# A pooling stage with 25 unread products in TensorE's waits and another order of scaling, and the front of a head loop with its rows in another order

## What was changed

In the pooling, ScalarE scales tile 4 ahead of the copy of tile 3's transpose, and copies tile 4's transpose ahead of the first silu. TensorE gets 6, 4, 5, 8 and 2 products of 94x512, each from data that are there already into a bank that is free at the time. In the front of the head loop, VectorE takes the remainder of head 1's rows ahead of the fourth head's row scaling, and the fourth head's (index 3) remainder ahead of the last logit tile of the second four; TensorE transposes that head ahead of that tile; ScalarE and GpSimd take weight pieces and the copies and sums of heads 0 to 2 in another order.

```diff
--- before.py
+++ after.py
@@ -2386,14 +2386,14 @@
             piece(0, 1, 3)
             for h in range(4, 8):
                 m_low(h)
+            piece(0, 2, 0)
             z_(0)
-            piece(0, 2, 0)
-            z_(1)
             piece(0, 2, 1)
             piece(1, 0, 0)
+            z_(1)
             piece(1, 0, 1)
+            piece(1, 0, 2)
             z_(2)
-            piece(1, 0, 2)
             piece(1, 0, 3)
             m_low(8)
             for i in range(FIRST, LAST + 1):
@@ -2459,11 +2459,12 @@
                     piece(0, 0, t)
                 if t == 4:
                     q.act(wsm[:, 6:7], ones[0:L, 0:1], ACT.Silu).then_inc(*f_a.up("silu"))
-                if t:
+                if t in (1, 2, 3):
                     turned(t - 1)
                 normed(t)
+            turned(3)
+            turned(4)
             silu(0)
-            turned(4)
             silu(1)
             q.act(wsm[:, 7:8], ones[0:L, 0:1], ACT.Exp).then_inc(*f_a.up("exp"))
             for h, (lo, hi) in enumerate(hv):
@@ -2575,14 +2576,14 @@
             z_(0)
             softmax_exp(3)
             attT(1)
-            z_(1)
             piece(0, 2, 1)
             piece(1, 0, 0)
             piece(1, 0, 1)
+            z_(1)
             attT(2)
-            z_(2)
             piece(1, 0, 2)
             piece(1, 0, 3)
+            z_(2)
             attT(3)
             m_(8)
             m_high(8)
@@ -2776,16 +2777,16 @@
             values(3)
             z_(0)
             burst(1, (0,))
+            att_lo(1)
             softmax_end(3)
-            att_lo(1)
             burst(1, (1,))
             z_(1)
             burst(1, (2,))
             att_lo(2)
             burst(1, (3,))
             z_(2)
+            att_lo(3)
             burst(1, (4,))
-            att_lo(3)
             m_full(8)
             for i in range(FIRST, LAST + 1):
                 todo = wz_todo(i)
@@ -2907,18 +2908,25 @@
             turn(1)
             pe_rows_mm(q, 1, 4)
             turn(2)
+            q.wait_ge(*gm_v.of(1, "x", 2))
+            pe_busy(q, 2, GUH[:, 0, :], 6)
             turn(3)
+            pe_busy(q, 2, GUH[:, 0, :], 4)
             first(0)
             turn(4)
+            q.wait_ge(*fx_lo.of(2))
+            pe_busy(q, 7, GUH[:, 0, :], 5)
             first(1)
             second(0)
             second(1)
+            pe_busy(q, 7, GUH[:, 0, :], 8)
             q.wait_ge(*pool_a.of("wx", 1))
             q.wait_ge(*pool_v.of("wx", "diag"))
             q.wait_ge(*fx_lo.of(2))
             for t in range(T5):
                 i = q.mm(PS[0:P, 7, L * t:L * t + L], WX[:, P * t:P * t + P], DGW[:, :], True, True)
             i.then_inc(*pool_mm.up("wxt"))
+            pe_busy(q, 5, GUH[:, 0, :], 2)
             q.wait_ge(*fx_lo.of(4))
             for t in range(T5):
                 q.wait_ge(*pool_v.of("w", t))
@@ -3061,8 +3069,8 @@
             attT(2)
             burst(1, (3,))
             z_(2)
+            attT(3)
             burst(1, (4,))
-            attT(3)
             m_(8)
             for i in range(FIRST, LAST + 1):
                 todo = wz_todo(i)
```

## The computation

```python
xn = _l2norm(x, d) * gamma_norm
q = (xn @ Wq_w + Wq_b).reshape(b, s, G, H, DQK)          # 8 x 16 heads of 128
kv = xn @ Wkv_w + Wkv_b
k, v = kv[..., :G * DQK], kv[..., G * DQK:]
w = silu(k @ aw1_w + aw1_b) @ aw2_w + aw2_b              # 625 x 100
w1 = softmax(w, axis=-1) / s
w2 = softmax(w, axis=-2) / L
w = (w1 + w2) / 2
kc = einsum('bsd,bsl->bld', k, w)                        # pooled keys and values, 100 rows
vc = einsum('bsd,bsl->bld', v, w)
qk = einsum('bsghd,blgd->bghsl', q, kc) / 128 ** 0.5
att = softmax(qk, axis=-1)
z = einsum('bghsl,blgd->bsghd', att, vc)                 # 128 heads
h1 = silu(l2norm(z) * wz_g1 @ wz_w1 + wz_b1)
out = silu(l2norm(h1) * wz_g2 @ wz_w2 + wz_b2)
x = x + out
```

## The kernel as it stood

| what | value |
|---|---|
| median of three runs | 2115.11 us (2111.87 to 2121.4) |
| profiled execution, its time | 2118.67 us |
| its span | 2116.9 us |
| TensorE busy | 2077.2 us (98%), 13298 instructions |
| VectorE, ScalarE, GpSimd busy | 1497.3, 1128.3, 873.5 us |
| mean granted clock of TensorE | 0.992 |
| chain that ended last | TensorE 91%, VectorE 4%, DMA 2% |

### Its profile

How to read it: one execution, slowest core, us unless ns; L and a number is a source line. 1 busy time by engine, 2 the same in 40 slices (tenths; PEclk the granted TensorE clock), 3 DMA queues, 4 the chain that set the end, 5 groups by cost and what they waited for, 6 DMA issues and landing times.

```text
span 2116.9 us, 36066 instructions
## 1 busy us (share of the span) xinstructions
PE 2077.2 (98%) x13298; PEld 1946.1 (92%) x13298; DVE 1497.3 (71%) x3218; ACT 1128.3 (53%) x3017; POOL 873.5 (41%) x706
## 2 busy tenths in 40 slices
PE   8998999998999999999999999999999999999998
PEld 7976666697899999999999999999999999999997
DVE  8768888753567777666777776766677777776776
ACT  4565666524555555545555555544555555554464
POOL 0010000201455555544555555554555555554461
PEclk9999999998999999999999999999999999999999
DMA  5203998920211222111111122211111122221110
GB/s 140 102 7 126 324 323 309 316 66 2 92 64 64 78 96 83 64 64 64 64 64 64 64 97 93 67 64 64 64 64 65 64 74 97 85 64 64 61 46 25
DMA packets 89162, 201.16 MB, mean 95 GB/s; under 512 B 8196, under 2 KB 12580, under 8 KB 88985
## 3 DMA queue, kind: packets, MB, share of 16 engines
q1 hardware_dynamic: 86746, 196.28, 27.2%
q0 software_dynamic: 2240, 2.57, 0.5%
HBM read 196.31 MB, written 2.51 MB: 94 GB/s over the span
## 4 chain that ended last, share of the span: by engine, by line
PE 91%; DVE 4%; DMA 2%; ACT 1%; issue 0%; POOL 0%; SPq 0%; DVEq 0%; POOLq 0%; ACTq 0%
PE PS L54 82%; PE PS L53 6%; PE PS L57 4%; DMA RAW<-in_L_ffn_w 1%; DMA YH<-y_rows,IH 1%; DVE JU L66 1%; DMA X<-in_x 0%; ACT HW L88 0%; POOL YH L125 0%; DVE LW L60 0%; DVE SM L75 0%; DVE OHsx L68 0%; DVE SM L60 0%; DVE ACC L60 0%; DVE JU L76 0%
## 5 line engine op out<-in xcount | busy, mean ns | idle before, releaser
L54 PE MATMUL PS<-ZH,WS 128*128 128x314 f32 x4096 | 947.6, 312 | 0.0
L54 PEld LDWEIGHTS PS<-ZH,WS 128*128 128x128 f32 x4096 | 693.3, 189 | 0.0
L54 PE MATMUL PS<-ZL,WS 128*128 128x314 f32 x2048 | 626.7, 306 | 0.0
L60 DVE TENSOR_TENSOR ACC<-ACC,PS 128x314 f32<-128x314 f32 x1008 | 476.4, 477 | 196.7 <-PE PS L54 186.8
L54 PEld LDWEIGHTS PS<-ZL,WS 128*128 128x128 f32 x2048 | 388.2, 190 | 0.0
L60 POOL TENSOR_TENSOR WS<-RAW,WS 128x512 fp32r<-128x512 f32 x256 | 326.5, 1297 | 117.0 <-ACT WS L88 117.0
L60 POOL TENSOR_TENSOR ZS<-ZS,ZQ 128x628 f32<-128x628 f32 x128 | 198.6, 1551 | 235.7 <-ACT ZQ L88 235.7
L60 POOL TENSOR_TENSOR ML<-MF,MH 128x400 fp32r<-128x400 f32 x124 | 130.4, 1052 | 348.0 <-ACT MH L88 348.0
L88 ACT ACTIVATE ZH<-PS,g1T 128x628 fp32r<-128x628 f32 x128 | 100.6, 786 | 318.5 <-PE PS L54 318.5
L88 ACT ACTIVATE EE<-EE,SM 125x100 f32<-125x100 f32 x640 | 233.0, 376 | 1.2 <-DVE SM L68 1.2
L88 ACT ACTIVATE MF<-PS 128x400 f32<-128x400 f32 x128 | 64.7, 505 | 303.8 <-PE PS L53 303.7
(11 more groups left out here) (364 smaller groups left out, 3577.1 us busy)
## 6 DMA issues: line engine op xcount, KB each, us to landing
RAW<-in_L_ffn_wz_w SPq DMA_DIRECT2D x66, 1024.0 KB, 6.6
RAW<-in_L_ffn_w SPq DMA_DIRECT2D x64, 1024.0 KB, 6.9
RAW<-in_L_ffn_Wq_w SPq DMA_DIRECT2D x32, 1024.0 KB, 8.7
CB<-c_rows SPq DMA_DIRECT2D x32, 195.3 KB
RAW<-in_L_gnn_W SPq DMA_DIRECT2D x4, 1024.0 KB, 16.4
RAW<-in_L_ffn_Wkv_w SPq DMA_DIRECT2D x4, 1024.0 KB, 14.8
RAW<-in_L_ffn_Wk_T SPq DMA_DIRECT2D x2, 1024.0 KB, 15.8
WB<-w_rows SPq DMA_DIRECT2D x6, 273.4 KB
```

Of the source, the lines that this page charges most:

```text
L54: return self.q.matmul(o, l, r, start=start, stop=stop)
L60: return Nothing() if self.q is None else self.q.tensor_tensor(out=o, in0=a, in1=b, op=op)
```

## Forecast, written ahead of the run

TensorE, 98% busy, was taken to wait on chains through the other engines, its clock paying for the waits. Pooling 5.4 us plus front 2.9 us gave 8.3 us off 2115.1: 2107 us, range 2101 to 2114.

## On the chip

New time over old: 0.9968, so close to no change.

The changed kernel takes 2106.73 us (median of 6 runs, 2105.32 to 2115.94), the kernel before beside it 2115.24 us (6 runs, 2111.87 to 2121.4). The medians lie 8.5 us apart. The ratio that goes with the runs is 0.9968, 95% interval 0.9954 to 0.9982, which is 6.8 us (3.8 to 9.7): faster, but by less than 0.5%.

The account below looks back on a forecast made before the run.

Parts of the forecast that it names:

- The filler holds the clock: Pooling: 25 unread products fill the waits; if the clock stays up, the forty products and ten before save 3.4 us.
- The order of the scaling: Pooling: last tile's transpose goes once the first hidden product ends; with full clock there, second hidden product 2 us earlier.
- The unread products fit the waits: Pooling: the unread products, about 0.23 us each at full clock, just fit.
- The front: Head loop's front: earlier remainders of heads 1 and 3 take waits of 0.78 and 1.56 us; with clock, 2.9 us.
- The clock's 1.0 us: Front: clock of 0.57 after second wait costs about 1.5 us of first tile products, counted at two thirds: 1.0 us.
- The way to the other side: Pooling and front: filler doesn't hold clock, its groups delay ready work, about 3 us, front gains nothing: 2118 us; slower 0.04.

## Looking back

### Why the total was right and one step of it wrong

The main cause of the 8.5 us is the unread products, which keep TensorE at its full clock through the pooling (2.4 GHz), where the kernel before had two stretches at 1.2 GHz. With them alone in the kernel before, the pooling took 35.73 us, as in the changed kernel (35.67), against 41.55 before; without them the changed kernel took 2111.48 us in place of 2106.73, and both stretches at a clock of 0.50 were back. The new order of scaling alone took 2115.58 us (ratio 1.000), the same with the products 2109.33 us (ratio 0.9975). The second cause is the front of the head loop: its new lists take 2109.33 us down to 2106.73. The parts add within their noise: the new pooling with the old front is 5.35 us below the kernel before (2109.33 against 2114.68), the new front and order without the products 3.20 below (2111.48), together 8.55, against 8.51 between the medians of the whole. The intervals of the two (3.2 to 7.2 and 0.2 to 6.1 us) are far wider than that agreement.

Less certain is how much of the products' gain in time lies in the pooling. The traces put 3.1 to 5.9 us there, by the length of the second low stretch without the products. Whether the products also make the clock's fall at the front rarer stays open: with the old front it fell in one of the two traces with the products and in both without them.

The total came out right partly by luck: in the pooling two errors partly cancel. The order was given some 0.8 us beside the clock and was worth 0.04; the clock gave back 1.4 us more in the traces than the forecast had, 1.0 at the forty instructions of the pooled inputs and the ten ahead of them, and 0.4 at the last tile's transpose. So the pooling came to 5.9 us there where 5.4 was forecast.

- **The filler holds the clock: right.** The forecast was 3.4 us at the forty instructions of the pooled inputs and the ten before them, on the reading that they ran at half clock (the low stretch ended at 515.6 us, 1 us before the forty did). From the start of the ten to the first key product the kernel before took 11.74 us (517.60 - 505.86), the changed one 7.37 (508.07 - 500.70): 4.37 us. The term was a little small for these two traces, mostly because the forty went at 0.116 us each (507.12 - 502.49, by 40) and not at the 0.133 of the products that the forecast took as its measure. In two other traces without the products, of the changed kernel without them and of the kernel before with the new order of scaling alone, the low stretch was shorter and the same distance 9.0 us, so the term there is 1.6 us. It depends on how long the low stretch lasts.
- **The order of the scaling: wrong, the step that failed.** It was to let the last tile's transpose go earlier and, with the clock, put the second hidden product 2 us earlier. It starts 1.50 us earlier, and practically all of that is the clock's. Counted from the first product of the last row matmul, it stands at 24.06 us in the kernel before, at 24.05 with the new order and no products, at 22.60 with the old order and the products, and at 22.56 with both. Of the 1.50 us, 1.10 are the first hidden product at full clock (3.21 us from its start to the transpose, then 2.11), and the rest is the last tile's transpose, which ran at half clock before (1.03 us, then 0.59). The order alone measured a ratio of 1.000 (0.999 to 1.001). The transpose had waited for the first hidden product on TensorE, not for the scaling: before, the scaling ended at 496.04 us and the transpose started at 497.63. And the 1.44 us wait behind it is no queueing at all but the chain of transpose, copy and remainder: before, the transpose ended at 498.66 us and the copy began at 498.70. The filler only fills that wait (five products from 493.27, then 0.29 us of idle): the distance from that transpose to the hidden product is 2.04 us in the changed kernel and 2.03 without the products, where that transpose ran at full clock too.
- **The unread products fit the waits: right.** None delays ready work by as much as a tenth of a microsecond. Counted from the same first product, the fourth tile's transpose stands at 16.74 us before and after, and the first hidden product at 18.37 and 18.41; the third group leaves 0.29 us of idle behind it; and from the second hidden product to the ten products ahead of the forty it is 5.74 us with the group of eight and without it; from the ten to the forty it is 1.79 us with the group of two and 1.78 without.
- **The front: right in size, half right in its cause.** The forecast was 2.9 us; in time the old front cost 2.6 us (2109.33 against 2106.73). The waits on two remainders (0.78 and 1.56 us) less what came back were put at 1.9 us, and measured 1.98 us between the traces at one clock (63.11 against 61.13 us). The forecast gave all of it to the earlier remainders, but with VectorE's and TensorE's new lists alone the front took 62.21 us, 0.90 less. The other 1.08 us need the weight pieces ahead of the copies on ScalarE and the sums on GpSimd, to which the prediction had given no gain of their own. The clock's 1.0 us stands for a chance: of the four traces with the old front and its 1.56 us wait, the clock fell behind the wait in three, where the loop behind the front was then 1.6 to 2.2 us longer than in the changed kernel and in two of them the front about 1 us longer too, and it stayed up in one.
- **The way to the other side**, as the forecast had it, was a filler that doesn't hold the clock, 2118 us. No window of the changed kernel in pooling or front is below 1.00, so it didn't come. The one run of the kernel with the last ten products alone took 2117.89 us by another way: a low stretch of 20 us at the keys, which cost 9.3 us at the front. One run of six of the changed kernel, 2115.94 us, lies as far above the others; whether for that reason no trace shows.

### What to carry to other kernels

Where TensorE waits 1 to 2 us several times in a row on short chains through other engines, count what the clock costs behind the waits as well as the waits: here 3 to 6 us behind some 6 us of idle, given back by unread products of known length that end just before the data come. Before an instruction is moved up on another engine, look in the timeline at whether the one that waits for it is not held by its own engine's list. And compare traces from mark to mark, since one execution's low stretches, also in code that nobody touched, are as large as such a change.

### What the runs showed of the hardware

- **The length of a low stretch isn't set by TensorE's instructions and waits alone.** The kernel before and the one with ScalarE's new order in the pooling alone have the same waits on TensorE there (1.29, 0.99, 1.44, 2.0 us), but the second low stretch lasted 10.2 us in the one (505.4 to 515.6 us, from windows of 1 us) and 3.4 in the other (506.5 to 510.0). The first stretch began 19.1 us behind the first product of the last row matmul in the one and 18.7 in the other. The Trainium skill, page "TensorE: Matmul & The Clock Gate", section "Part 1: The HAM clock gate (the "warmup" mystery)", says that the hardware judges TensorE's activity in a free-running way that isn't tied to the kernel's start, so that a change of clock can come at another place from run to run. The traces here agree in that, by the 19.1 and 18.7 us.
- **A fall can follow waits that are harmless elsewhere.** Waits of 0.59 and 0.41 us among small key products came just ahead of 20 us at 0.50 in one of the eight traces (the changed kernel with the last ten products alone). The other seven have the same waits there and no fall behind them.
- **A repeated part is steady.** From the first product of the output weight to the end it takes 1534.4 to 1534.6 us in the five traces whose clock doesn't fall there, and 1536.0 to 1536.6 us in the three where it does.
- **Unchanged code moves too.** From 80 to 100 us, long before the change, the granted clock was 1.00 in two of the eight traces, 0.91 in four and 0.83 in two, and the pooling began at 472.4 to 472.7 us in the first two, 473.6 to 474.6 in the four and 475.7 to 476.1 in the last two.
